# A two-layer relational graph convolution: the first layer's matmul gather begins one lap earlier, and its operand is split earlier

**Trace summary.** How to read it: one execution, slowest core, us unless ns; L and a number is a source line. 1 busy time by engine, 2 the same in 40 slices (tenths; PEclk the granted TensorE clock), 3 DMA queues, 4 the chain that set the end, 5 groups by cost and what they waited for, 6 DMA issues and landing times.

```text
span 800.6 us, 21993 instructions
## 1 busy us (share of the span) xinstructions
PE 719.8 (90%) x5829; PEld 695.5 (87%) x5829; DVE 669.5 (84%) x1023; ACT 572.4 (71%) x1731; POOL 593.3 (74%) x631
## 2 busy tenths in 40 slices
PE   0489999999999989999978989999899989999896
PEld 0489899989999989999878988889899989989896
DVE  7878898998898879888477988889889889889882
ACT  7787778777867768777386767667677767767661
POOL 7777777777777777777657777777777777777774
PEclk9999999999999999999999999999999999999999
DMA  7422232232232232232222222222222222222221
GB/s 239 127 56 59 60 114 60 60 115 59 63 113 59 63 111 60 62 111 60 60 92 56 59 59 60 63 59 60 60 61 60 59 60 63 60 60 64 59 58 46
DMA packets 41293, 58.67 MB, mean 73 GB/s; under 512 B 13788, under 2 KB 27088, under 8 KB 41168
## 3 DMA queue, kind: packets, MB, share of 16 engines
q0 software_dynamic: 19968, 40.93, 19.4%
q1 hardware_dynamic: 19008, 15.60, 6.2%
q10 hardware_dynamic: 2192, 0.73, 0.4%
HBM read 46.08 MB, written 4.84 MB: 64 GB/s over the span
## 4 chain that ended last, share of the span: by engine, by line
POOL 42%; PE 21%; issue 18%; DVE 7%; SPq 6%; DMA 2%; ACT 2%; ACTq 1%; DVEq 0%
POOL gathered L421 42%; PE gather_ps L1047 9%; PE window_ps L1002 6%; SPq L304 4%; DVE source_onehot L771 3%; PE edge_ps L1047 2%; PE block_ps L1102 2%; DMA gathered<-rows,src_sb 1%; SPq L307 1%; PE block_ps L1114 1%; ACT h_rows L485 1%; PE block_ps L1082 1%; PE block_ps L1080 1%; DVE gathered L782 1%; ACTq L304 1%
## 5 line engine op out<-in xcount | busy, mean ns | idle before, releaser
L421 POOL DMA_INDIRECT gathered<-rows,src_sb x608 | 574.8, 945 | 193.3 <-issue 181.2
L771 DVE TENSOR_TENSOR source_onehot<-other_block_ps,constants_sb 128x1664 fp32r<-128x1664 f32 (+1 forms) x276 | 497.6, 1817 | 18.0 <-PE edge_ps L1047 12.2
L540 ACT ACTIVATE select<-constants_sb,key 128x96 f32<-128x96 f32 x766 | 224.8, 364 | 147.4 <-PE window_ps L1002 128.0
L548 ACT ACTIVATE select<-select,weight,minus_weight 128x96 f32<-128x96 f32 x766 | 298.2, 457 | 31.5 <-issue 6.8
L1047 PE MATMUL gather_ps<-parts,source_onehot 128*128 128x256 f32 x2300 | 309.5, 288 | 1.3 <-DVE source_onehot L771 1.3
L1047 PEld LDWEIGHTS gather_ps<-parts,source_onehot 128*128 128x128 f32 x2300 | 284.3, 191 | 2.5 <-DVE source_onehot L771 2.4
L1002 PE MATMUL window_ps<-select,gathered 128*128 128x96 f32 x1492 | 201.7, 278 | 36.2 <-DMA gathered<-rows,src_sb 26.5
L1002 PEld LDWEIGHTS window_ps<-select,gathered 128*128 128x128 f32 x1492 | 185.7, 194 | 47.1 <-issue 23.6
L747 DVE TENSOR_TENSOR sums<-sums,window_ps 128x96 f32 x392 | 98.1, 250 | 76.3 <-PE window_ps L1002 51.9
L1047 PE MATMUL edge_ps<-parts,source_onehot 128*128 128x256 f32 x1150 | 155.4, 289 | 6.3 <-DVE parts L790 5.1
L1047 PEld LDWEIGHTS edge_ps<-parts,source_onehot 128*128 128x128 f32 x1150 | 143.1, 192 | 10.7 <-DVE parts L790 5.6
(11 more groups left out here) (92 smaller groups left out, 216.4 us busy)
## 6 DMA issues: line engine op xcount, KB each, us to landing
rowwise_rows<-rows SPq DMA_DIRECT2D x1536, 0.5 KB
act_rows<-rows ACTq DMA_DIRECT2D x1024, 0.5 KB
gathered<-rows,src_sb POOLq DMA_INDIRECT x608, 2.6
sums<-zeros SPq DMA_DIRECT2D x6, 1024.0 KB
x_sb<-x_blocks SPq DMA_DIRECT2D x5, 320.0 KB, 5.5
rows<-h_rows SPq DMA_DIRECT2D x5, 320.0 KB, 2.7
rows<-h_rows SPq DMA_DIRECT2D x24, 64.0 KB
out_rows<-h_rows SPq DMA_DIRECT2D x24, 64.0 KB
```

Source lines behind the costliest of these rows:

```text
L421: nc.gpsimd.indirect_dma_start(out=gathered[:, s, k, :], out_offset=None, in_=rows[l], in_offset=bass.IndirectOffsetOnAxis(ap=src_sb[:, t: ...
L540: last = nc.scalar.activation(select[:, s, k, :], numbers[:, 0:COLS], ACT.Abs, bias=key[:, ds(g * GROUP + k, 1)], scale=-1.0)
L548: last = nc.scalar.activation(select[:, s, k, :], select[:, s, k, :], ACT.Relu, bias=weight[:, ds(g * GROUP + k, 1)], scale=minus_weight[: ...
L771: nc.vector.tensor_tensor(source_onehot[:, blocks, :], sources_ps[:, None, k * P:(k + 1) * P].to_broadcast([P, count, P]), node_id[:, bloc ...
```

**Old kernel.**

| | before |
|---|---|
| time, median of 3 runs | 802.5 us (802.22 to 802.87) |
| the profiled execution: its own time, its span | 802.44 us, 800.6 us |
| busy, share of the span: PE, DVE, ACT, POOL | 90%, 84%, 71%, 74% |
| POOL, gathers of line 421 | 608 calls, 945 ns each, 181.2 us between them put down to issue |
| POOL, gathers of line 421, waits for PE's window sums | 4.0 us in 13 waits, the longest 0.3 us |
| POOL, gathers of line 421, the wait between the layers | 8.1 us |
| PE, waits for gathered tiles | 26.5 us in 32 waits, the longest 2.3 us |
| chain that ended last, largest shares | POOL 42%, PE 21%, issue 18% |

**Computes.**

```python
def _rgcn_conv(x, src, dst, edge_type, edge_weight, W, root, bias):
    xj = x[src]
    m = jnp.zeros((xj.shape[0], W.shape[2]), dtype=x.dtype)
    for r in range(W.shape[0]):
        mask = (edge_type == r).astype(x.dtype)[:, None]
        m = m + mask * (xj @ W[r])
    m = m * edge_weight[:, None]
    out = jax.ops.segment_sum(m, dst, num_segments=x.shape[0])
    return out + x @ root + bias

h = jnp.maximum(_layernorm(x, axis=-1), 0.0)
h = relu(_rgcn_conv(h, src, dst, edge_type, ew, W1, root1, b1))
out = x + _rgcn_conv(h, src, dst, edge_type, ew, W2, root2, b2)
```

**Change tried.** In the first layer the matmul gather begins with lap 1 and no longer with lap 2. So POOL fetches 13 tiles in lap 1 in place of 16, and DVE and PE make six pieces and three joins more. The five subtractions that make the second part were done one each behind groups 1 to 5; they are now done behind group 0 (chunks 0 and 1) and group 1 (chunks 2, 3 and 4). In DVE's order, pieces 0 and 1 of lap 1 stand between these two groups of subtractions. The second layer is as it was.

```diff
-MATMUL_FROM = (2, 0)
+MATMUL_FROM = (1, 0)
 HALVES = (slice(0, 13), slice(13, BLOCKS))
 PIECES = len(MATMUL_SLOTS) * len(HALVES)
...
-FIRST_SPLITS = {1: (0,), 2: (1,), 3: (2,), 4: (3,), 5: (4,)}
+FIRST_SPLITS = {0: (0, 1), 1: (2, 3, 4)}
```

**Predicted.** POOL was taken to set the first layer's pace; lap 2 beginning some 5.6 us later gave 802.5 + 5.6, about 808.1 us. The prediction was 808.0 us, 804.8 to 811.0, slower by over 0.2% with 0.88.

**Outcome.** New time over old: 1.0082, so slower.

The changed kernel takes 809.2 us (808.65 to 810.02) against 802.6 us for the kernel before, timed beside it. The ratio is 1.0082 with an interval of 1.0070 to 1.0094, so it is slower by 6.7 us. The profiled execution has a span of 807.0 us against 800.6.

What follows compares the result with a forecast made beforehand.

Steps and rivals of the forecast that it cites:

- POOL sets the first layer's pace, and early time isn't won back: First layer: POOL's gathers run without a gap to the layer's end, so what POOL loses or wins early reaches the end.
- The first gather of the second layer: Start of the second layer: that layer only moves, with no gain or loss of its own.
- The wait for group 4 makes POOL late: Lap 2's first gather, refilling slot 0: POOL stands still from 41.2 to 50.5 us and begins some 5.6 us later.
- The last subtraction: DVE, ahead of lap 1's piece 0: five subtractions, two pieces and two windows after 34.4 us, ending near 42.5 us.
- the time from PE's first piece to the end of group 4: PE, lap 1: 10.2 us in the next lap, less 2.2 us for a block's product, leaves 8.0 us.
- PE, late as it is, frees the later slots in time: After lap 2's start: POOL is gap-free again, and PE, about 8 us later, should still free the slots.
- The condition for the other side: Lap 2's start: group 4 summed by 41.2 us makes the saving net, 798.8 us; faster had chance 0.06.
- The three gathers saved: POOL, lap 1: three gathers of 0.94 us, each 0.30 us to the next, save 3.7 us in all.

**Why the prediction was right, and where its sum was off.**

**The main cause.** The change lets PE make three tiles of lap 1 (the second sixteen tiles of the layer) by multiplying one-hots, in six pieces. Three of these pieces stand ahead of PE's sum of group 4, lap 1's first group, and their operand is ready only at 41.7 us, as DVE finishes its last subtraction then. So PE sums group 4 at 51.2 us in place of 39.9, and one lap later, at group 8, it is still 9.1 us behind. POOL was through with lap 1 at 41.1 us, but lap 2 begins by refilling group 4's slot (its place in SBUF), and POOL stands still for 10.4 us until that slot is given back. Saving three gathers (3.7 us) pays for part of the standstill; the rest, 6.48 us, goes through the gap-free gathers of the first layer to its end (6.40 us), and the kernel takes 809.2 us in place of 802.6. When POOL alone was held back in the unchanged kernel, by 7.71 us at the same place and with no work added, the kernel took 810.1 us, 7.3 us more than the kernel before beside it (802.8 us): a standstill there is enough for the whole loss.

**POOL sets the first layer's pace, and early time isn't won back: held.** Over four kernels the shift at lap 2's start (the change +6.48, POOL held +7.71, early subtractions alone +0.34, lap 1's pieces cut down -1.73 us) reached the layer's last gather as +6.40, +7.51, +0.44 and -1.31 us. The first gather of the second layer, which the prediction had only move, came 6.39 us later in the changed kernel, and the span grew by 6.4 us.

**The wait for group 4 makes POOL late: held, but mis-sized.** The prediction had lap 2 begin 5.6 us later, with group 4 summed near 50.5 us; it began 6.48 us later, with group 4 summed at 51.2 us. The last subtraction ended a little sooner than thought (41.7 against 42.5 us), which hides part of the other error. The term that was off is the time from PE's first piece to the end of group 4: 8.0 us, taken from the next lap in the trace of before, against 51.19 - 41.79 = 9.40 us. Of that, the first 25 matmuls are 5.71 us against 4.62 us in the stretch that served as model. POOL's gather then began 0.28 us behind the sum, which the prediction hardly counted. So the sum came to 808.1 us and the measured time is 809.2 us.

**PE, late as it is, frees the later slots in time: held.** The prediction had PE about 8 us late there; it was 9.1 us late at group 8, and POOL, itself 6.48 us late, waited for no further slot: its other 17 waits for PE average 0.31 us, the ordinary pause.

**The condition for the other side was too narrow.** The prediction said that the change would pay if group 4 were summed by 41.2 us. Freed of that wait, by giving lap 1's tiles rows of their own, POOL began lap 2 at 41.5 us and the kernel still took 808.9 us: POOL then stood still 9.29 us ahead of lap 3, for group 8. A better condition is that PE must not be behind by more than POOL's lead covers, at any slot. In the trace of before, group 4 was summed at 39.9 us and POOL began to refill its slot at 45.0 us, a lead of 5.1 us; the change put PE 11.3 us back there, and 11.3 - 5.1 = 6.2 us is near the 6.48 us that lap 2 came late. Group 8 was summed at 57.5 us and its slot refilled from 61.2 us on, a lead of 3.7 us; with lap 1's tiles in rows of their own PE was 9.2 us back there, and 9.2 - 3.7 = 5.5 us is near the 5.73 us that lap 3 came late. When the subtractions alone were moved, PE came to group 8 1.2 us late and the time stayed within the measurement (ratio 1.0001).

**The three gathers saved are real, and small.** With lap 1's pieces cut to one block each, so that most rows of its three tiles were left out, the kernel took 801.6 us, 1.2 us less than the kernel before (ratio 0.9983, 0.9974 to 0.9993). POOL still waited 2.04 us there, so not all of the 3.7 us came through.

**Reading busy shares.** The Trainium skill (Perfetto Trace Analysis, Identifying the Most-Contended Engine) takes occupancy as a fair measure of how near GpSimd is to its limit. By that POOL, busy for 74% of the span before the change, would be further from its limit than DVE at 84%. This trace differs: of POOL's gathers of line 421, 574.8 us are busy and 181.2 us are the pauses between two gathers, together 94% of the span, and of the standstills of 10.4, 8.1 and 9.3 us that three runs made early in the first layer, none was won back by its end.

**What to carry to other kernels.**

When work moves from an engine that runs without gaps to one that works a fixed number of buffers behind it, compare two numbers first: how late the new work makes the consumer, and how much lead the buffers give (here 11.3 us against 5.1 us at the first reuse of a buffer, and 9.1 us against 3.7 us at the next). If the lateness is larger, more buffers for one lap can just move the standstill to the next reuse, as they did here (10.4 us ahead of lap 2 became 9.3 us ahead of lap 3). What follows for placing the work is an inference that no run here tried: put it where its operands are already there and the consumer is idle. Here PE first waited 5.43 us for the operand, and the start one lap earlier was not worth having.

**What the runs showed of the hardware.**

A short pause of PE was followed by a stretch at half clock, in two of the runs. With POOL alone held back, PE waited 2.63 us for a tile ahead of group 8, after a stretch at a granted clock of 1.00 in which it was busy for 3.60 of 4.00 us. PE's timeline of that kernel:

```profile
59.19 1.99 PE L1004 MATMUL window_ps<-select,gathered 128*128 128x96 f32 x8 [2.63 <-DMA gathered<-rows,src_sb]
60.88 5.15 PE L1049 MATMUL gather_ps<-parts,source_onehot 128*128 128x256 f32 x25
65.87 1.03 PE L1004 MATMUL window_ps<-select,gathered 128*128 128x96 f32 x8
```

The same kernel in stretches (us, then busy us and instructions of PE, PEld, DVE, ACT and POOL, granted clock, DMA share, GB/s):

```profile
52.00:56.00 4.00, 3.60 (x30) 3.28 (x29) 3.67 (x5) 3.77 (x13) 2.69 (x3) 1.00 0.13 35
56.00:59.00 3.00, 0.56 (x5) 0.36 (x4) 1.01 (x3) 2.29 (x8) 2.09 (x4) 0.90 0.18 49
59.00:61.00 2.00, 1.81 (x9) 1.84 (x9) 0.00 (x0) 0.00 (x0) 1.70 (x2) 0.50 0.26 71
61.00:63.00 2.00, 2.00 (x11) 2.00 (x11) 0.51 (x2) 1.66 (x6) 1.39 (x3) 0.50 0.12 34
63.00:66.00 3.00, 3.00 (x19) 3.00 (x19) 2.09 (x2) 1.06 (x3) 2.39 (x3) 0.63 0.28 71
66.00:70.00 4.00, 4.00 (x38) 4.00 (x37) 2.92 (x4) 2.94 (x10) 2.96 (x4) 1.00 0.20 51
```

At 0.50, the lower level of 1.2 GHz, the eight window matmuls took 1.99 us against 1.03 us at 1.00, and the 25 matmuls of two pieces 5.15 us, with the clock back only near their end, against 3.24 us in the changed kernel's lap 1 (from 50.98 us). With the subtractions alone moved, PE waited 3.32 us ahead of 55.36 us, and the granted clock from 56 to 58 us was 0.50. The Trainium skill (TensorE: Matmul & The Clock Gate, What's actually happening) says that the lower of two clock levels is the default and that activity releases it; the rows of the held-back kernel from 52 to 70 us agree. In the changed kernel the first 25 matmuls of lap 1 took 5.71 us after 5.43 us of idleness, about as long as at 0.50, but the granted clock of that stretch reads 1.00:

```profile
44.00:46.00 2.00, 2.00 (x11) 2.00 (x10) 1.03 (x1) 0.00 (x0) 0.00 (x0) 1.00 0.02 5
```

Eleven matmuls in 2 us of a busy PE are as many of the same shape as in the row at 0.50 from 61 to 63 us above. So that part of the 9.40 us has the look of the lower clock and isn't shown to be it.
